# Third normalisation, token choice, gather and experts in one block of a Perceiver layer

**Profiler page.** The page is one execution under the profiler, slowest core; times in us unless marked ns, Lnnn a source line. Parts: engine busy times, 40 slices in busy tenths (PEclk is TensorE's granted clock), DMA queues, the critical chain, the costliest instruction groups (busy, mean ns, idle before and its releaser), DMA issues. The chain is left out here.

```text
span 1846.5 us, 24012 instructions; the slowest of 8 cores (1827.4 to 1846.5 us)
## 1 busy us (share of the span) xinstructions
PE 1706.4 (92%) x9046; PEld 994.2 (54%) x9046; DVE 1166.5 (63%) x1207; ACT 971.2 (53%) x1573; POOL 784.6 (42%) x348
## 2 busy tenths in 40 slices
PE   6999989999999999999999999998889992699999
PEld 5777767773333333333333333334675562478887
DVE  5856424546777767776777777734435756577776
ACT  3433333336666666666666666675334521267665
POOL 0100000006999998888999999973001201000000
PEclk9999989999999999999999999998899995799999
DMA  9989898548555434554543454321473305079995
GB/s 255 249 252 279 277 222 216 182 148 196 120 108 126 94 88 104 121 113 108 121 92 94 104 125 108 91 58 46 170 240 94 95 1 205 6 257 333 333 333 187
DMA packets 171096, 293.07 MB, mean 159 GB/s; under 512 B 14114, under 2 KB 92578, under 8 KB 157602
## 3 DMA queue, kind: packets, MB, share of 16 engines
q1 hardware_dynamic: 170980, 291.53, 56.7%
HBM read 230.32 MB, written 61.16 MB: 158 GB/s over the span
## 5 line engine op out<-in xcount | busy, mean ns | idle before, releaser
L777 DVE CUSTOM_DVE_ANT_0 ps<-ps,xa_bias 128x2048 f32<-128x2048 f32 x256 | 588.6, 2299 | 262.8 <-PE ps L595 262.8
L765 POOL TENSOR_TENSOR xa_sums<-xa_p,xa_sums 128x1024 f32<-128x1024 f32 x294 | 698.7, 2377 | 79.1 <-ACT xa_p L744 43.0
L744 ACT ACTIVATE xa_p<-ps 128x512 f32<-128x512 f32 x1024 | 543.5, 598 | 267.2 <-PE ps L638 263.0
L654 PE MATMUL ps<-xa_p,xa_v 128*32 128x512 f32 x2048 | 378.3, 614 | 0.0
L656 PE MATMUL ps<-xa_p,xa_ones 128*32 128x512 f32 x704 | 373.8, 614 | 0.0
L638 PE MATMUL ps<-xa_q,xa_k 98*128 98x512 f32 x1024 | 348.6, 440 | 1.0 <-ACT xa_q L714 0.7
L638 PEld LDWEIGHTS ps<-xa_q,xa_k 98*128 98x128 f32 x1024 | 168.4, 190 | 268.0 <-ACT xa_p L744 221.3
L765 POOL TENSOR_TENSOR xa_sums<-xa_p 128x1024 f32<-128x1024 f32 x16 | 38.1, 2379 | 370.0 <-ACT xa_p L744 370.0
L595 PE MATMUL ps<-xa_km,xa_qm 32*128 32x512 f32 x1024 | 130.2, 497 | 23.7 <-DVE xa_mx L777 23.7
L1600 DVE TENSOR_TENSOR ex_w_lo<-m_parts,ex_w_hi 128x2048 fp32r<-128x2048 f32 x64 | 146.0, 2282 | 2.5 <-ACT ex_w_hi L1573 2.5
L675 PE MATMUL ps<-w_wv_hi,xa_k 128*128 128x512 f32 x480 | 123.2, 399 | 11.9 <-DVE xa_k L794 11.9
(11 more groups left out here) (202 smaller groups left out, 2169.0 us busy)
## 6 DMA issues: line engine op xcount, KB each, us to landing
m_parts<-in_w_gate_up SPq DMA_DIRECT2D x64, 1024.0 KB, 6.5
xa_k<-scr_k SPq DMA_DIRECT2D x192, 256.0 KB
c_raw<-in_ctx SPq DMA_DIRECT2D x31, 1024.0 KB, 12.7
xa_km<-scr_k SPq DMA_DIRECT2D x64, 256.0 KB, 6.1
xa_v<-scr_v SPq DMA_DIRECT2D x32, 512.0 KB, 8.9
scr_k<-proj_khi SPq DMA_DIRECT2D x15, 1024.0 KB, 13.5
scr_k<-proj_klo SPq DMA_DIRECT2D x15, 1024.0 KB, 16.2
scr_v<-xa_p SPq DMA_DIRECT2D x15, 1024.0 KB, 6.2
```

The lines of the kernel that those rows point to most:

```text
L654: nc.tensor.matmul(g["ps"][j * XD:(j + 1) * XD, O, :], m["v"][:, n % 2, tile, :], weights(n, tile), start=(group == 0), stop=(tile + 3 >= ...
L744: nc.scalar.activation(m["p"][:, pair % RING, tile % 2 * BANK:(tile % 2 + 1) * BANK], g["ps"][:, SCORES + slot_of["score", n, tile] % SBAN ...
L765: nc.gpsimd.tensor_tensor(mine, m["p"][:, pair % RING, :], mine if i > 1 else m["p"][:, (n * PAIRS + on_pool[n][0]) % RING, :], ALU.add).t ...
L777: nc.vector.tensor_tensor_reduce(out=products, in0=products, in1=m["bias"][:, c].rearrange("p r x -> p (r x)"), scale=1.0, scalar=-3.0e38, ...
```

**Timings so far.**

- time, median of 3 runs: 1849.67 us (1848.76 to 1867.44)
- profiled execution, its own time: 1848.25 us
- span of its slowest core (core 6): 1846.5 us
- spans of the eight cores: 1827.4 to 1846.5 us
- TensorE matmul busy: 1706.4 us, 92% of the span
- VectorE / ScalarE / GpSimd busy: 1166.5 / 971.2 / 784.6 us

**Reference program.**

```python
x = x + cross_attention(layernorm(x), ctx)     # ctx: 8192 rows
x = x + self_attention(layernorm(x))
x = x + ffn(layernorm(x))                      # the part around the change

def ffn(x, gate_w, w_gate, w_up, w_down):      # E = 8 experts, inner width 2048
    B, S, D = x.shape                          # per batch: 512 tokens, 512 features
    k = S // E * 2                             # each expert takes 128 tokens
    affinity = softmax(einsum('bsd,ed->bse', x, gate_w)).transpose(0, 2, 1)
    gating, idx = top_k(affinity, k)
    x_in = x[bidx, idx]
    h = silu(einsum('bekd,eid->beki', x_in, w_gate)) * einsum('bekd,eid->beki', x_in, w_up)
    x_e = einsum('beki,edi->bekd', h, w_down)
    return zeros_like(x).at[bidx, idx].add(gating[..., None] * x_e)
```

**Change tried.** Normalisation, choice, gather and experts become one function with one block, `routed_experts`. The constants of the choice and the first weights are asked for at its start; the normalised rows and their transpose lie in the last two weight slots, which are fetched once these have been read. Logits of a row tile come between the transposes. The first two parts' high halves are made by ScalarE and their low halves by GpSimd after the rows' own halves. The residual's columns are picked before the logits' maximum. The last `match_replace` is left out. The gather goes by halves of experts, and the first expert's product waits for the first half only.

```diff
+def routed_experts(nc, g, ins, parts, landed, out):
...
+    FIRST = 2
...
+        rows = parts[:, SLOTS - 1, 0:ROWS * D].rearrange("p (t d) -> p t d", t=ROWS)
+        xT = parts[:, SLOTS - 2, 0:KT * S].rearrange("p (k c) -> p k c", k=KT)
...
+        def chosen(part, n):
+            return part[:, n % KT, n // KT * (E // 2):(n // KT + 1) * (E // 2), :]
...
+            sp.dma_start(m["gw"][:], ins["gate_w"]).then_inc(s["landed"], 16)
+            sp.dma_start(m["tok_col"][:], ins["tok_col"]).then_inc(s["landed"], 16)
+            fetch_part(sp, ins, parts, landed, 0)
+            fetch_part(sp, ins, parts, landed, 1)
             sp.dma_start(m["tok_row"][:], ins["tok_row"]).then_inc(s["consts"], 16)
             sp.dma_start(m["pick"][:], ins["pick"]).then_inc(s["consts"], 16)
+            for n in range(2, SLOTS - 2):
+                fetch_part(sp, ins, parts, landed, n)
+            sp.wait_ge(s["logits"], ROWS)
+            fetch_part(sp, ins, parts, landed, SLOTS - 2)
+            sp.wait_ge(s["row_lo"], ROWS)
+            fetch_part(sp, ins, parts, landed, SLOTS - 1)
...
+        def _(pool):
+            for t in range(ROWS):
+                pool.wait_ge(s["row_hi"], t + 1)
+                nc.gpsimd.tensor_tensor(m["row_lo"][:, t], rows[:, t], m["row_hi"][:, t].bitcast(F32), ALU.subtract).then_inc(s["row_lo"], 1)
+            for n in range(FIRST):
+                pool.wait_ge(s["hi"], n + 1)
+                nc.gpsimd.tensor_tensor(m["w_lo"][:, n], slot(n)[:, 0:GATE_UP], m["w_hi"][:, n].bitcast(F32),
+                                        ALU.subtract).then_inc(s["lo_first"], 1)
...
+            def turn_rows(t):
+                pe.wait_ge(s["rows"], t + 1)
+                for k in range(KT):
+                    last = nc.tensor.transpose(g["ps"][:, t, k * P:(k + 1) * P], rows[:, t, k * P:(k + 1) * P], g["ident"][:])
+                last.then_inc(s["turned"], 1)
+
+            def logits(t):
+                pe.wait_ge(s["xt"], t + 1)
+                for k in range(KT):
+                    last = nc.tensor.matmul(g["ps"][:, 4, t * E:(t + 1) * E], xT[:, k, t * P:(t + 1) * P], m["gw"][:, k, :],
+                                            start=(k == 0), stop=(k == KT - 1))
+                last.then_inc(s["logits"], 1)
+
             def hidden(n):
                 e = n // PARTS
-                pe.wait_ge(s["lo"], n + 1)
+                if n < FIRST:
+                    pe.wait_ge(s["lo_first"], n + 1)
+                else:
+                    pe.wait_ge(s["lo"], n - FIRST + 1)
+                if n % PARTS == 0:
+                    pe.wait_ge(s["xlo"], KT if e < E // 2 else OUTS)
...
+            pe.wait_ge(s["landed"], 32)
+            turn_rows(0)
+            for t in range(1, ROWS):
+                turn_rows(t)
+                logits(t - 1)
+            logits(ROWS - 1)
...
+            for n in range(OUTS):
+                if n == 5:
+                    pe.wait_ge(s["sel"], 2 + QB)
+                count = 0
+                for q in range(QB):
+                    if n == 0:
+                        pe.wait_ge(s["row_lo"], ROWS)
+                        pe.wait_ge(s["sel"], 2 + q + 1)
+                    for part in (m["row_hi"], m["row_lo"]):
+                        last = nc.tensor.matmul(g["ps"][:, n, :], part[:, q, n % KT * P:(n % KT + 1) * P],
+                                                m["sel"][:, q, n // KT * BANK:(n // KT + 1) * BANK],
+                                                start=(count == 0), stop=(count == 2 * QB - 1))
+                        count += 1
+                last.then_inc(s["prod"], 1)
...
-            high(0)
-            high(1)
+            act.wait_ge(s["var"], 1)
+            nc.scalar.activation(m["sd"][:], m["ve"][:], ACT.Sqrt).then_inc(s["sd"], 1)
+            for t in range(ROWS):
+                act.wait_ge(s["turned"], t + 1)
+                nc.scalar.copy(xT[:, :, t * P:(t + 1) * P], g["ps"][:, t, :].rearrange("p (k c) -> p k c", k=KT)).then_inc(s["xt"], 1)
+            act.wait_ge(s["prob"], 2)
+            nc.scalar.activation(m["p"][:], m["p"][:], ACT.Exp).then_inc(s["exped"], 1)
+            for t in range(ROWS):
+                nc.scalar.copy(m["row_hi"][:, t], rows[:, t]).then_inc(s["row_hi"], 1)
+            for n in range(FIRST):
+                high(n)
+            for n in range(OUTS):
+                act.wait_ge(s["prod"], n + 1)
+                nc.scalar.copy(chosen(xin_hi, n), product(n)).then_inc(s["xhi"], 1)
...
-            low(0)
+            nc.vector.tensor_scalar(m["ve"][:], g["moments"][:, :, 1], EPS, None, ALU.add).then_inc(s["var"], 1)
+            dve.wait_ge(s["sd"], 1)
+            nc.vector.reciprocal(m["rstd"][:], m["sd"][:]).then_inc(s["rstd"], 1)
+            dve.wait_ge(s["rstd"], 1)
+            for t in range(ROWS):
+                nc.vector.tensor_scalar(rows[:, t, :], g["x"][:, t, :], g["moments"][:, t, 0:1], m["rstd"][:, t:t + 1],
+                                        ALU.subtract, ALU.mult).then_inc(s["rows"], 1)
+            dve.wait_ge(s["consts"], 32)
+            residual_columns()
+            dve.wait_ge(s["logits"], ROWS)
...
+                if r < CAP // TOP - 1:
+                    nc.vector.match_replace(m["aff"][:, 1 - r % 2, :], best, m["aff"][:, r % 2, :], NEG).then_inc(s["top"], 1)
...
+            for n in range(OUTS):
+                dve.wait_ge(s["xhi"], n + 1)
+                nc.vector.tensor_tensor(chosen(xin_lo, n), product(n), chosen(xin_hi, n).bitcast(F32), ALU.subtract).then_inc(s["xlo"], 1)
             for n in range(ALL):
-                if n + 1 < ALL:
+                if FIRST <= n + 1 < ALL:
                     low(n + 1)
                 dve.wait_ge(s["silu"], n + 1)
...
-                if n == 0:
-                    dve.wait_ge(s["consts"], 32)
-                    residual_columns()
...
-            m = buffers(nc, ctx, "m", idx_col=([P, E], F32), gate=([P, E], F32), xin_hi=([P, KT, E, CAP], F32R), xin_lo=([P, KT, E, CAP], F32R),
-                        parts=([P, SLOTS, GATE_UP + PART // P * COLS], F32))
-            with ExitStack() as routing:
-                r = buffers(nc, routing, "r", rows=([P, ROWS, D], F32), hi=([P, ROWS, D], F32R), low=([P, ROWS, D], F32R),
-                            sel=([P, NB, QB, E * CAP], F32R), xT=([P, KT, NB * S], F32))
-                normalise_rows(nc, g, "2", r["xT"], keep=r["rows"])
-                dispatch(nc, g, r["xT"], ins, r["sel"], m["idx_col"], m["gate"], r["rows"], r["hi"], r["low"], m["xin_hi"], m["xin_lo"],
-                         m["parts"], landed)
-            experts(nc, g, ins, m["xin_hi"], m["xin_lo"], m["gate"], m["idx_col"], m["parts"], landed, out)
+            parts = buffers(nc, ctx, "m", parts=([P, SLOTS, GATE_UP + PART // P * COLS], F32))["parts"]
+            routed_experts(nc, g, ins, parts, landed, out)
```

More of the change, by code:

```diff
@@ L1350, in fetch_part @@
     sp.dma_start(parts[:, n % SLOTS, GATE_UP:], ins["w_down"][e, c]).then_inc(landed[n % SLOTS], 16)
-def dispatch(nc, g, xT, ins, sel, idx_col, gate, rows, rows_hi, rows_lo, xin_hi, xin_lo, parts, landed):
-    PAIRS = NB * E
+def routed_experts(nc, g, ins, parts, landed, out):
+    PAIRS = E
     TOP = 8
     NEG = -3.0e38
[L1364 to L1417, removed]
-                if n == 0:
[L1419 to L1476, removed]
@@ L1479, in experts @@
-def experts(nc, g, ins, xin_hi, xin_lo, gate, idx_col, parts, landed, out):
+    OUTS = KT * 2
     ALL = E * PARTS
@@ L1487, in experts @@
     LAST = PARTS + DOWN_LAG - 1
+    FIRST = 2
     with ExitStack() as ctx:
-        s = semaphores(nc, ctx, "ex", "consts hi lo hidden silu h turned ht used y onehot put picked sum stored")
+        s = semaphores(nc, ctx, "ln2", "var sd rstd rows turned xt")
+        s |= semaphores(nc, ctx, "rt", "landed row_hi row_lo logits prob exped affturned aff top turned2 spread done sel prod xhi xlo")
+        s |= semaphores(nc, ctx, "ex", "consts hi lo lo_first hidden silu h hturned ht used y onehot put picked sum stored")
         m = buffers(nc, ctx, "ex", w_hi=([P, HIGHS, GATE_UP], F32R), w_lo=([P, 2, GATE_UP], F32R), silu=([P, 2, PART], F32),
@@ L1492, in experts, with product @@
                     tok_row=([P, S], F32), at=([P, 2, S], F32), pick=([P, D // COLS], F32), own=([P, 2, ROWS, COLS], F32))
+        m |= buffers(nc, ctx, "rt", idx_col=([P, E], F32), gate=([P, E], F32), xin_hi=([P, KT, E, CAP], F32R), xin_lo=([P, KT, E, CAP], F32R),
+                     row_hi=([P, ROWS, D], F32R), row_lo=([P, ROWS, D], F32R), sel=([P, QB, E * CAP], F32R),
+                     ve=([P, ROWS], F32), sd=([P, ROWS], F32), rstd=([P, ROWS], F32), gw=([P, KT, E], F32), tok_col=([P, QB], F32),
+                     mx=([P, ROWS], F32), p=([P, ROWS, E], F32), total=([P, ROWS], F32), aff=([PAIRS, 2, S], F32),
+                     val=([PAIRS, CAP], F32), idx=([PAIRS, CAP], U32), idxf=([PAIRS, CAP], F32))
```

(79 more changed lines are left out.)

**Forecast.** After the last attention product a chain without overlap bounds the time, until TensorE sets the pace in the last five slices. Savings of 3.3, 0.7 and 12.3 us sum to 16.3: 1833 us, 8 times in 10 between 1827 and 1841.

**Outcome.** The edit saved 0.59% of the run time.

The changed kernel takes 1835.87 us (median of 20 runs) against 1849.22 us for the kernel before (20 runs). The ratio is 0.9941 with a 95% interval of 0.9919 to 0.9962: 0.59% faster, 10.9 us (7.0 to 15.0). (The medians hold disturbed runs too and differ by 13.4 us; the ratio leaves those out.) The profiled execution took 1835.41 us; its slowest core is core 1.

The account below looks back on a forecast made before the run.

Parts of the forecast that it names:

- The start of the experts: Last gather matmul to third hidden product's end: with two parts prepared during the choice, 22.0 us becomes 9.7, 12.3 saved.
- The logits: Before the logits: TensorE's 4.26 us wait for a constant goes, about 1 us comes back at the first transpose; 3.3 us saved.
- its way to end slower: VectorE waits for the columns' constants (some 8 us) and GpSimd's first-weight subtractions (10 us) slow the choice: 1851 us.
- The choice: In the choice of tokens: the last replacement goes, 0.7 us saved.
- The steady part of the experts: Last five of 40 slices: TensorE, busy 90% or more, sets the pace and the change leaves that alone.

**Why the prediction came near, and which step of it failed.**

The forecast was 1833 us, 16.3 us faster, from three terms: 3.3 us at the logits, 0.7 us at the choice, 12.3 us at the start of the experts, and nothing lost later. Measured was a ratio of 0.9941 (0.9919 to 0.9962), 10.9 us.

**The start of the experts: right, and the main cause of the gain.** From the last gather matmul to the end of the third hidden product the stage went from 22.01 to 9.92 us, 12.1 us less. Without the preparation of the first two parts, and all else of the change kept, this takes 15.62 us and the kernel is only 0.2% faster than before (ratio 0.998, 0.9969 to 0.9991) instead of 0.59%. So the preparation during the choice carries 5.7 of the 12.1 us, though the forecast credited it with all of them; the 9.7 us that it left over were near the 9.92 measured. The other 6.4 come with the rest of the merged block, which was not taken apart by runs. The traces show where they lie: without the preparation the wait ahead of the first product was 4.80 us against 6.19 before, as ScalarE no longer stood 1.29 us at the border of two blocks; and the third product, which before waited 2.93 us and took 4.6, followed almost at once and took 3.1, as the residual's columns, 2.8 us on VectorE, no longer stand between the second and third low halves. A part of each is the clock: in the 4 us in which its hidden products began, TensorE was granted 0.51 of its clock behind the wait of 6.19 us, 0.60 behind that of 4.80, and 1.00 in the changed kernel, which does not wait there. The Trainium skill, page "TensorE: Matmul & The Clock Gate", section "HAM oscillation — how this bites in real kernels", tells of a kernel that waits for transfers between short bursts of matmuls, and advises to restructure its loop so that TensorE keeps its full clock; here the waits were for VectorE, and this trace agrees with its 0.51 and 1.00.

**The logits: the mechanism was right, the term too large.** The logits do end 3.0 us earlier (13.52 instead of 16.52 us into the stage; 3.3 forecast), and about 0.9 us was given back as assumed, while the first transpose waits for the constants. But the maximum over them begins only 1.9 us earlier, as VectorE first picked the residual's columns and waited for their constant, asked for behind two parts of weights: it ended VectorE's wait 10.2 us after its issue on core 1, where the maximum started 3.0 us after the logits. With the columns moved behind the choice, the maximum follows the logits by 0.04 us. The forecast had named this wait, but only in its way to end slower, and left it out of the sum. The Trainium skill, page "DMA: Bandwidth & Descriptors", section "Queues, rings and completion order", says that each DMA engine takes the descriptors of a ring in their order; the 10.2 us behind 2 x 1152 KB of weights and a constant of 256 KB agree with that.

**The choice: right.** The left-out replacement gave 0.66 us for a forecast 0.7. GpSimd's work on the first weights did not slow the choice, as the way to end slower had feared: 9.0 us of subtraction lay beside it, and its operations kept 663 ns.

**The steady part of the experts: the step that failed.** The forecast said that TensorE sets the pace there and that the change leaves that alone. TensorE did set it, but the mean step of its matmuls went from 229 to 234 ns, a part from 3.42 to 3.47 us, and the stretch from the third to the last product from 214.99 to 217.99 us: a loss of 3.0 us, the largest part of the gap between forecast and measurement. The cause is where the merged buffers lie in a partition. With the changed kernel's buffers put back at their addresses of before, its period, from the start of one part's product to the next, was 3.42 us on every core and the stretch 214.87 us; and the kernel before, with 32 unused bytes ahead of its experts' buffers and nothing else changed, took 217.72 us.

Of the 5.4 us between forecast and measurement, about 3.0 are these addresses, 1.4 the logits' term (3.3 less 1.9), 0.2 the experts' start, and 0.6 came after the last product. The split is that of one trace of each kernel, and the measured gain is known to within 7.0 to 15.0 us. The last 0.6 us lie behind the kernel's last issue of a store: from its end to the span's end it is 1.6 us on every core before and 1.8 to 2.3 us in the changed kernel, while VectorE's final additions take as long (0.88 and 0.89 us). Why the stores end later stays open; without the first parts' preparation it is 1.6 us again, and the stretch 7.87 us.

**What to carry to other kernels.**

When ScalarE and GpSimd stand idle ahead of a matmul stage, prepare the stage's first operands there: it removes the wait and the slow matmuls behind it. Work that is off the path goes where its engine waits anyway, and not ahead of an instruction that the path needs; a constant that is asked for behind weights arrives with them. When buffers are merged or reordered, compare the mean step of the untouched matmuls with the trace before: five nanoseconds a matmul took back 3.0 us of what the other stretches had won.

**What the runs showed of the hardware that was not expected.**

The address of TensorE's operands within a partition changes the step of its matmuls: 229 ns in the mean with rows and weights at bytes 25568 and 132064 of a partition, 234 ns at 157696 and 99232, with loads of 188 ns in both (128x128 rounded fp32 weights, 128x512 products, clock 1.00). Thirty-two unused bytes ahead of the experts' buffers were enough to bring most of it about in the kernel before (214.99 to 217.72 us from the third to the last hidden product), and 32 ahead of the gathered rows gave back less than a third of it in the changed kernel (217.99 to 217.06 us), so the offset of the two operands to each other modulo 64 is not the whole rule; the rule stays open. In the second case the gathered rows were, of the buffers used at every part, the only ones to move; whether the weights' address counts by itself was not tried. Transfers are not needed for it: in the changed kernel's first product no transfer moved (0 GB/s in the window of 1597 to 1601 us), and four matmuls took 0.94 us from 1598.10 to 1599.04, as they do later beside transfers of 332 GB/s; with the buffers back at their old addresses, four of its first product, also at 0 GB/s, took 0.91 us. The Trainium skill, page "SBUF — State Buffer", section "SBUF: two separate sides", says that transfers and engines reach SBUF by separate ports and cannot slow each other; the equal 0.94 us agrees. ScalarE was busy in those windows too, so its part is not excluded, and no run here shows what in the address costs the time.
